# First queries in three rounds, filler products at the start, values signalled by halves, second tokens loaded last

**Profile.** The page is one execution under the profiler, slowest core; times in us unless marked ns, Lnnn a source line. Parts: engine busy times, 40 slices in busy tenths (PEclk is TensorE's granted clock), DMA queues, the critical chain, the costliest instruction groups (busy, mean ns, idle before and its releaser), DMA issues. The chain is left out here.

```text
span 686.9 us, 13608 instructions
## 1 busy us (share of the span) xinstructions
PE 613.5 (89%) x5244; PEld 417.2 (61%) x5244; DVE 526.6 (77%) x957; ACT 407.2 (59%) x617; POOL 307.9 (45%) x359
## 2 busy tenths in 40 slices
PE   5989788888899899899997877999999999999984
PEld 2435444453444635544564553689989999989963
DVE  4487566628877798877857789698999999999716
ACT  3564487863366455455551314488888987987604
POOL 9121164645337244625552333425464753763224
PEclk9899899999999999999999999699999999999998
DMA  8304453385001610111011007687888779786246
GB/s 239 137 0 153 155 155 126 121 264 228 1 1 65 261 46 5 58 63 32 1 62 62 0 1 237 215 286 240 301 290 282 259 268 294 264 274 226 87 169 227
DMA packets 67248, 105.74 MB, mean 154 GB/s; under 512 B 4688, under 2 KB 47400, under 8 KB 66160
## 3 DMA queue, kind: packets, MB, share of 16 engines
q1 hardware_dynamic: 63440, 94.65, 40.8%
q0 software_dynamic: 3744, 10.23, 4.4%
HBM read 81.86 MB, written 22.94 MB: 153 GB/s over the span
## 5 line engine op out<-in xcount | busy, mean ns | idle before, releaser
L249 DVE TENSOR_REDUCE rowmax<-M 128x1 f32<-128x512 f32 (+3 forms) x176 | 104.5, 636 | 36.2 <-PE M L239 34.1
L222 PE MATMUL HB<-xT,w 128*128 128x256 f16 (+1 forms) x1104 | 106.7, 256 | 1.4 <-DVE xT L1672 1.4
L700 ACT ACTIVATE probs<-R 128x1024 f32<-128x1024 f32 x80 | 80.4, 1027 | 45.8 <-PE R L1054 45.5
L1838 PE MATMUL YB<-w,h 128*128 128x256 f16 x936 | 105.9, 273 | 0.1
L222 PEld LDWEIGHTS HB<-xT,w 128*128 128x128 f16 x1104 | 94.3, 98 | 11.6 <-DVE xT L1672 2.8
L1838 PEld LDWEIGHTS YB<-w,h 128*128 128x128 f16 x936 | 91.5, 98 | 10.7 <-issue 0.4
L1492 ACT ACTIVATE hf<-HB,b 128x256 f32<-128x256 f32 (+1 forms) x184 | 70.1, 444 | 38.7 <-PE HB L222 37.4
L562 POOL TENSOR_SCALAR_AFFINE_SELECT probs<-probs 128x256 f32<-128x256 f32 x128 | 49.8, 408 | 92.2 <-ACT probs L700 91.4
L1399 POOL DMA_INDIRECT xg<-scratch_xs,src x39 | 68.9, 1768 | 35.0 <-DVE src L1660 12.6
L1407 POOL DMA_INDIRECT scratch_ys<-y,dst x39 | 43.1, 1106 | 90.6 <-ACT y L1472 85.0
L1684 DVE SCALAR_TENSOR_TENSOR w<-w2f,w 128x2048 f16<-128x2048 f32 x23 | 52.6, 2288 | 9.0 <-ACT w L1478 8.0
(11 more groups left out here) (287 smaller groups left out, 1074.0 us busy)
## 6 DMA issues: line engine op xcount, KB each, us to landing
w1f<-in_W SPq DMA_DIRECT2D x23, 1024.0 KB
w2f<-in_W SPq DMA_DIRECT2D x23, 1024.0 KB
scratch_ax<-stage SPq DMA_DIRECT2D x16, 256.0 KB, 2.5
scratch_vw<-stage SPq DMA_DIRECT2D x16, 256.0 KB, 2.8
vw<-scratch_vw SPq DMA_DIRECT2D x4, 1024.0 KB, 6.0
a_x<-scratch_ax SPq DMA_DIRECT2D x4, 1024.0 KB, 8.1
parts<-scratch_ys SPq DMA_DIRECT2D x8, 512.0 KB, 8.4
scratch_qk<-qk SPq DMA_DIRECT2D x6, 512.0 KB, 3.6
```

The source lines that it names most:

```text
L222: last = nc.tensor.matmul(out, left(a, k), right(b, k), start=(k == 0 and m == 0), stop=(k == n - 1 and m == 2))
L249: return nc.vector.tensor_reduce(rowmax[:, t, par * PAIRS + p0:par * PAIRS + p0 + pairs], bank[:, 0:pairs * wide].rearrange("p (n w) -> p ...
L700: A.activation(probs[:, n % RING, :, :], bank[:, :, :], ACT.Exp, scale=1.0 / (QS * QS)).then_inc(empty, 1)
L1838: last = M.matmul(YB[q][:, t, :], h[:, q, a, m, t * 128:t * 128 + 128], w2[:, q, b, m, :], start=((m, a, b) == (0, 0, 0)), stop=((m, a) == ...
```

**Starting point.**

| what | value |
|---|---|
| median of 3 runs | 686.85 us (682.27, 686.85, 746.16) |
| the profiled execution | 688.68 us, span 686.9 us, mean granted TensorE clock 0.973 |
| PE busy | 613.5 us (89% of the span) |
| DVE busy | 526.6 us (77%) |
| ACT busy | 407.2 us (59%) |
| POOL busy | 307.9 us (45%) |
| PE busy from 20 to 40 us, from 480 to 640 us | 19.48 of 20, 159.69 of 160 |

**Reference program.**

```
q, k, v = heads(x @ Wq + bq), heads(x @ Wk + bk), heads(x @ Wv + bv)      # 16 heads of 16
x = layernorm(x + softmax(causal(q k^T / 4)) v @ Wo + bo)
q, k, v = heads(x @ w_q), heads(ctx @ w_k), heads(ctx @ w_v)              # 16 heads of 64
x = layernorm(x + softmax(q k^T / 8) v @ w_out + b_out)
logits = x @ Wg.T ; top 2 of 8 experts ; w = softmax(top 2)
x = layernorm(x + sum over the 2 experts of w * (gelu(x @ W1 + b1) @ W2 + b2))
```

**Patch.** Four edits. Ahead of the first transposition TensorE runs five filler products into that step's own bank. The step q:0:0 runs four filler products into its own bank, then its twelve products in three rounds by operand instead of chunk by chunk: high weights with high tokens, high weights with low tokens, low weights with high tokens, each round with the wait for its own operands ahead of it. For the values of the context ScalarE signals after the first of two halves (diag_hi), and VectorE begins the low part of that half on this signal instead of on that of the whole. The loads of load_rest are issued ahead of the tokens of the second batch instead of behind them.

```diff
@@ -161,6 +161,9 @@
 """
 
 
+WARM = {("xT", 0, 0): (5, ("xT", 0, 0))}
+
+
 def steps_of(text):
 
     parts = [word.split(":") for word in text.split()]
@@ -336,6 +339,7 @@
     const_step, consts, stack_set, aug_set, pad_set, diag_set, bias_done = (
         sem("const_step"), sem("consts"), sem("stack_set"), sem("aug_set"), sem("pad_set"), sem("diag_set"),
         sem("bias_done"))
+    diag_hi = sem("diag_hi")
     hi_done, w_hi, w_lo, wout_hi, wout_lo, wg_hi, wg_lo, a_lo = (
         sem("hi_done"), sem("w_hi"), sem("w_lo"), sem("wout_hi"), sem("wout_lo"), sem("wg_hi"), sem("wg_lo"),
         sem("a_lo"))
@@ -430,10 +434,10 @@
         stack_lines = dram["qk"].rearrange("(t q e c) s -> t e q (c s)", t=2, e=128, c=DC)
         for kind, b, n in STEPS:
             if kind == "x_in":
+                if b == 1:
+                    load_rest()
                 filled(sp, g, "xT", b - 1, 1)
                 tokens(b, x_tok, x_in)
-                if b == 1:
-                    load_rest()
             elif kind == "xr_in":
                 if b == 0:
                     sp.wait_ge(wout_lo, 1)
@@ -660,6 +664,8 @@
                         rows, out = diagonal(b, 0, par)
                         last = A.activation(out, flat(bank[rows, :, :]).rearrange("p (k n) -> p k n", n=KV), ACT.Copy,
                                             scale=1.0 / WS)
+                        if par == 0:
+                            last.then_inc(diag_hi, 1)
                     last.then_inc(hi_done, 1)
             elif kind == "wo":
                 act.wait_ge(wo_in, 16)
@@ -789,8 +795,11 @@
                     lo(keys(b, 1), r, lambda bank: flat(bank[:, :, :]), keys(b, 0), 1.0 / WS, "kv", b, n)
                 else:
                     slot, _ = r.at("kv", b, n)
-                    dve.wait_ge(hi_done, his.upto("kv", b, n))
                     for par in range(2):
+                        if par == 0:
+                            dve.wait_ge(diag_hi, b - 1)
+                        else:
+                            dve.wait_ge(hi_done, his.upto("kv", b, n))
                         rows, out = diagonal(b, 1, par)
                         last = V.scalar_tensor_tensor(out, flat(R[slot][rows, :, :]).rearrange("p (k n) -> p k n", n=KV),
                                                       1.0 / WS, diagonal(b, 0, par)[1], ALU.mult, ALU.subtract)
@@ -917,18 +926,43 @@
                 last = M.transpose(bank[:, t * 128:t * 128 + 128], src[:, t, c * 128:c * 128 + 128], ident[:, :])
             last.then_inc(full, 1)
 
+        def run_idle(many, use):
+
+            bank, _ = opened(g, *use)
+            for _ in range(many):
+                M.matmul(bank[:, :].rearrange("p (n w) -> p n w", w=128), ident16[:, :],
+                         ident16[:, :].unsqueeze(1).to_broadcast([128, 4, 128]), start=True, stop=True)
+
         pe.wait_ge(consts, 1)
         for kind, b, n in STEPS:
+            if (kind, b, n) in WARM:
+                run_idle(*WARM[kind, b, n])
             if kind == "xT":
                 pe.wait_ge(x_in, 16 * b + 16)
                 transposed(x_tok, kind, b, n)
             elif kind == "q":
+                bank, full = opened(r, kind, b, n)
+                if (b, n) == (0, 0):
+                    for _ in range(4):
+                        M.matmul(bank[:, 0, :].rearrange("p (n w) -> p n w", w=128), ident16[:, :],
+                                 ident16[:, :].unsqueeze(1).to_broadcast([128, 4, 128]), start=True, stop=True)
+                    pe.wait_ge(hi_done, his.upto("xT", 0, DC - 1))
+                    pe.wait_ge(w_hi, 1)
+                    for w, x in ((0, 0), (0, 1), (1, 0)):
+                        if x == 1:
+                            for c in range(DC):
+                                freed_slot(pe, g, "xT", 0, c)
+                        if w == 1:
+                            pe.wait_ge(w_lo, 1)
+                        for m in range(2):
+                            for c in range(DC):
+                                last = M.matmul(bank[:, m, :], w_hl[:, w, 0, c, m * 128:m * 128 + 128], xT[:, x, c, :],
+                                                start=(w, x, c) == (0, 0, 0), stop=(w, c) == (1, DC - 1))
+                    last.then_inc(full, 1)
+                    continue
                 if n == 0:
                     for c in range(DC):
                         freed_slot(pe, g, "xT", b, c)
-                    if b == 0:
-                        pe.wait_ge(w_lo, 1)
-                bank, full = opened(r, kind, b, n)
                 for m in range(2):
                     last = three(nc, bank[:, m, :], lambda hl, c: w_hl[:, hl, n, c, m * 128:m * 128 + 128],
                                  lambda hl, c: xT[:, hl, c, :], DC)
```

**Effect.** Change in run time: -1.1%.

| | before | after |
|---|---|---|
| median | 685.5 us (4 runs, 682.27 to 746.16) | 677.77 us (4 runs, 675.48 to 679.01) |
| ratio | 1 | 0.9889, 95% interval 0.9856 to 0.9923 |
| the profiled execution | 688.68 us, span 686.9, clock 0.973 | 675.48 us, span 673.7, clock 0.984 |
| PE busy | 613.5 us | 610.0 us |

The 746.16 is a disturbed run: it stands in no ratio, but it is in the median of 685.5, and the other three have a median of 684.15. So the medians are 7.7 us apart as they stand and 6.4 us without that run, while the two profiled executions are 13.2 us apart: the trace of before shows a run above its median, that of after the fastest of its four.

The account below looks back on a forecast made before the run. It took the start as one chain from tokens to scores, with TensorE nearly always busy behind and bounding the experts' stage. 686.85 less 3.8 us for earlier first queries gave 683.0 us, range 677.5 to 689.

Parts of the forecast that it names:

- Start of the rounds near 8.5 us, ScalarE at about 11.2, 3.8 us ahead: First queries: two rounds start near 8.5 us on high weights; ScalarE copies at about 11.2 instead of 15.04, gaining 3.8.
- the fillers would bring the faster pace before the queries: Kernel start: fillers keep TensorE running from about 2.3 us, so the faster pace is reached before the query products.
- If the pace stays slow: First queries, slower case: twelve products of 0.38 us end at 13.1 and the gain is 1.8 us.
- All of it is carried to the end, 683.0 us: Whole kernel: the 3.8 us lead reaches the end, as the experts' stage is bound by TensorE; 686.85 becomes 683.0.
- The values by halves save a few tenths at two steps, most of it hidden: Values of the context: signalling by halves saves a few tenths of a us at two steps, most of it hidden.
- Second tokens land near 27 us, their transposition comes at about 31, no stall: Second batch: tokens issued behind the gate weights land near 27 us; transposition at about 31 instead of 34.85, no stall.
- Throttled stretches may move or lengthen, and would cost: Clock, strongest way to no gain: added start work brings a throttled stretch costing 3 us or more, ending at 690.

Follow-up runs that it names:

- the repeat: The whole change without an edit, run again beside fillers and rounds on one chip: 680.58 us (12 runs), ratio 0.9920 to the kernel before.

**Why the prediction was nearly right, and where it missed.**

The main cause of the gain is that the first queries are ready 3.7 us earlier. ScalarE copied them at 11.34 us instead of 15.04, since TensorE ran filler products from 2.33 us and was at its faster pace when the real products came, and since these no longer waited for the low weights. The fillers alone moved this copy by 2.35 us and gave a ratio of 0.9962 (0.9936 to 0.9988, 12 runs), the only part that is clear of noise by itself. The rounds alone moved it by 1.81 us and gave 1.0001 (0.997 to 1.0031): their products began at 8.58 us, but mostly at the slow pace, 4.54 us for twelve instead of 2.75. Fillers and rounds together gave 0.9951 (0.9927 to 0.9976) on one chip and 0.9921 (0.9887 to 0.9954) on another, and the whole change 0.9889 (0.9856 to 0.9923) in four runs and 0.9920 (0.9890 to 0.9951) in twelve. So these two edits carry most of the gain. How large the lead is hangs on the trace it is taken from: in the kernel with only the load order and the signals changed, whose TensorE starts as before, the copy came at 14.12, and against that the lead is 2.8 us.

Point by point:

- *Start of the rounds near 8.5 us, ScalarE at about 11.2, 3.8 us ahead.* Measured 8.48, 11.34 and 3.70. This held. That the fillers would bring the faster pace before the queries held too.
- *If the pace stays slow, twelve products of 0.38 us end at 13.1 and the gain is 1.8 us.* With the rounds and no fillers the copy came at 13.23, 1.81 us ahead. Part of that agreement is luck: 0.38 us comes of counting thirteen weight loads as products, though the loads run one ahead; the slow products were 0.43 us apart, so that twelve would take 5.1 us, and they took 4.54 because the pace doubled before they were through.
- *All of it is carried to the end, 683.0 us.* The direction held and the size was too small: 677.77, 6.4 us under the 684.15 of before, and 6.3 us (680.58 against 686.92) in the repeat, against 3.8 forecast; the ratio of the repeat, 0.9920, makes it 5.5. The lead was carried and grew: over the trace of before, both traces of the whole change lead by 8.7 us or more from 85 us on, of which 3.1 belong to the throttled stretch below.
- *The values by halves save a few tenths at two steps, most of it hidden.* This step of the sum failed. TensorE was waiting for exactly these values: its wait fell from 4.14 to 3.11 us at the second of the two steps, and by 85 us the lead had grown by 1.4 to 2.2 us in the three traces that had halved signals, by nothing in the four that had not. What the forecast had not looked at was the wait of TensorE for these values, 4.14 us in the trace of before. The timed runs do not confirm the 1.4 to 2.2 us at the end: with and without load order and halves the change measured 0.9920 and 0.9921 on one chip, with intervals of 2 us either way, and the load order with halves alone measured 0.9988 (0.9955 to 1.0021). But the runs with them had a mean granted clock of 0.975 and those without 0.979; at the same clock, by an estimate from the runs, those with them would be 1.6 us faster (95% interval 0.7 to 2.5). So this gain is shown in the traces as far as 85 us, made likely at the end by that estimate, and not seen in the times as measured.
- *Second tokens land near 27 us, their transposition comes at about 31, no stall.* The gate weights ahead of them were issued at 11.05 us and not at 14, so the tokens were issued at 16.11, took 7.5 and landed at 23.6; their transposition came at 28.04 without a wait. The two traces with and without the new load order are level until 70.9 us, so up to there it neither cost nor gave.
- *Throttled stretches may move or lengthen, and would cost.* They counted the other way in the traces compared first. Before ran at a granted clock of 0.50 from 25 to 31 us, after at 1.00, and this was worth 3.1 us of the 13.2 between the two profiled executions. As far as the traces tell it is no merit of the change: with only the load order and the signals changed and TensorE's start as before, the clock was 1.00 there as well, with the fillers alone and the rounds alone too, and none of the seven other traces had the stretch. The kernel before was traced only once, so how often it has this stretch is open. The trace that the forecast read was an unlucky execution, 688.68 us where 36 runs on another chip had a median of 684.65. Another 1.4 us came between 85 and 190 us, as before had run at 0.57 from 175 to 179 us and after at full clock. It is not of this one trace alone: all five traces with the rounds gained 1.4 to 1.9 us there and ran at 1.00 from 160 to 185 us, while the fillers alone and the load order with halves gained 0.45 and nothing and had a stretch of 0.66 from 169 to 174. Why is open. The last 1.6 us came ahead of the first load of parts in the tail (the lead grew from 11.66 to 13.31), where the second trace of the whole change gained 1.1. That second trace leads by 10.75 and not 13.31 at this place; most of the difference came by 393 us (8.72 against 10.74), behind a stretch that ran at 0.57 from 362 to 366 us and that only it had of the two. Over twelve runs the mean clock of the whole change was 0.975, and of before on the same chip 0.976, so the gain is not one of clock.

The Trainium skill, in "TensorE: Matmul & The Clock Gate", section "What's actually happening", says that the throttled state is the default and that activity releases it. The traces agree: with fillers from 2.33 us the first query products ran at 0.23 us each, without them at 0.43 at first. The same section says that the monitor's window does not restart with the kernel, so that the moment of release varies between runs; the traces agree that it varies, as two kernels with the same idle 2.98 us and the same first product at 9.8 us copied the first queries at 15.04 and 14.12.

**What to carry to other kernels.**

At the start of a kernel, an earlier start of the first products is worth only a part while TensorE is at its slow pace (1.81 us here, and 3.70 with fillers ahead of them): fill the wait for the first load with products that nothing reads, and order the real ones by which operand is ready first. Before pricing a change of under 1% from one trace, look at its granted clock stretch by stretch and at where its time lies among the runs; here a single throttled stretch of 3.1 us was nearly as large as the 3.8 us that were forecast. And when a signal is split, first look who waits for the last half: here TensorE waited 4.14 us, VectorE began 1.04 us earlier by the split signal, and the wait fell by 1.03.

**What the runs showed of the hardware.**

TensorE ran 512-column products 0.43 us apart at its slow pace and about 0.21 apart at its fast one, which are its levels of 1.2 and 2.4 GHz, while the granted clock of the profile stood at 1.00 for both in the first 20 us. Two weight loads of the timeline of before show the slow spacing, and the window around them the clock:

```profile
11.04 0.15 PEld L222 LDWEIGHTS R<-xT,w_hl 128*128 128x128 f16 x1 [0.28 <-issue]
11.47 0.15 PEld L222 LDWEIGHTS R<-xT,w_hl 128*128 128x128 f16 x1 [0.28 <-issue]
```

```profile
10.00:15.00 5.00, 5.00 (x14) 1.77 (x13) 0.80 (x1) 0.00 (x0) 5.00 (x3) 1.00 1.01 293
```

So in these traces the slow stretch at the start does not show in that column, and only the spacing of the products shows it. Later stretches do show in it, at 0.50.

TensorE's idle time ahead of the products of the values with w_out fell from 4.14 to 3.11 us where the values were signalled by halves. The twelve products behind it then ran in 1.55, 1.82 and 2.38 us in three traces, and in 2.7 in the five with the long wait. The stretch at 0.50 around them was 3.4 us long in those three, and 6.8 in before and in both traces of fillers and rounds; but the fillers alone and the rounds alone, with the long wait too, had 3.4 as well. Whether the wait sets its length is open.

Runs of one kernel on one chip lay 10 us apart: 679.62 and 689.20 for the kernel before, with mean granted clocks of 0.986 and 0.973. About 0.5 us went with each 0.001 of clock. One more run took 694.55 us at 0.979, so the clock does not account for every one.
